# A graph attention stage whose ScalarE steps are lagged by one more unit

**Profiler page.** The page is one execution under the profiler, slowest core; times in us unless marked ns, Lnnn a source line. Parts: engine busy times, 40 slices in busy tenths (PEclk is TensorE's granted clock), DMA queues, the critical chain, the costliest instruction groups (busy, mean ns, idle before and its releaser), DMA issues. The chain is left out here.

```text
span 8452.2 us, 145588 instructions
## 1 busy us (share of the span) xinstructions
PE 5920.1 (70%) x31574; PEld 4136.8 (49%) x31574; DVE 5126.5 (61%) x14004; ACT 4320.3 (51%) x10294; POOL 5604.5 (66%) x4923
## 2 busy tenths in 40 slices
PE   0222227778787677687777778888677777699998
PEld 0222225666566455565555556666433333355554
DVE  1212214444444355687787767777666666599999
ACT  0000002234444355598888878888522222277777
POOL 0777777767777766466566644444366666599999
PEclk9555559999989788899999989999888888799999
DMA  9888866689999899988898889999522222244443
GB/s 317 297 286 290 294 229 205 212 266 320 328 332 336 233 239 243 246 261 261 261 277 265 272 249 307 306 308 309 178 68 74 77 80 79 79 144 147 147 147 122
DMA packets 1310954, 1920.99 MB, mean 227 GB/s; under 512 B 169869, under 2 KB 632177, under 8 KB 1310672
## 3 DMA queue, kind: packets, MB, share of 16 engines
q1 hardware_dynamic: 1098502, 1471.88, 51.1%
q0 software_dynamic: 150528, 289.36, 16.6%
q10 hardware_dynamic: 61690, 157.43, 5.1%
HBM read 1036.71 MB, written 929.20 MB: 233 GB/s over the span
## 5 line engine op out<-in xcount | busy, mean ns | idle before, releaser
L670 POOL DMA_INDIRECT hop_raw<-R,idx_g x784 | 839.8, 1071 | 469.4 <-issue 392.5
L679 POOL DMA_INDIRECT T<-hop_rows,idx_s x784 | 848.9, 1083 | 426.2 <-issue 217.8
L1652 POOL DMA_INDIRECT layer_raw<-R,idx_g x392 | 433.8, 1107 | 573.9 <-issue 564.3
L789 PE MATMUL ps<-ident,first_raw 128*128 128x128 f32 x392 | 109.0, 433 | 811.6 <-DMA first_raw<-in_x_dram,idx_g 811.6
L1890 POOL DMA_INDIRECT T<-att_rows,idx_s x392 | 390.7, 997 | 366.2 <-ACT att_rows L1986 263.7
L646 POOL DMA_INDIRECT edges_raw<-R,idx_g x392 | 430.3, 1098 | 208.8 <-issue 180.7
L670 POOL DMA_INDIRECT first_raw<-in_x_dram,idx_g x392 | 417.5, 1065 | 227.4 <-issue 124.0
L810 ACT COPY first_xt<-ps 128x512 f32<-128x512 f32 x98 | 57.4, 585 | 973.3 <-PE ps L789 973.3
L1881 POOL DMA_INDIRECT s_h<-xa,idx_t x392 | 409.3, 1044 | 185.4 <-issue 140.8
L2136 POOL TENSOR_TENSOR inv_root<-f_var,minus_half 128x12 f32<-128x12 f32 x204 | 478.2, 2344 | 56.6 <-DVE f_var L2277 56.6
L837 DVE COPY first_rows<-row_place 128x16 f32 (+1 forms) x98 | 18.3, 187 | 795.7 <-PE ps L796 795.7
(11 more groups left out here) (301 smaller groups left out, 20705.9 us busy)
## 6 DMA issues: line engine op xcount, KB each, us to landing
T<-fill SPq DMA_DIRECT2D x196, 512.0 KB
T<-fill ACTq DMA_DIRECT2D x196, 512.0 KB
hop_na<-T SPq DMA_DIRECT2D x392, 256.0 KB
layer_nag<-T SPq DMA_DIRECT2D x196, 512.0 KB
T<-fill ACTq DMA_DIRECT2D x196, 264.0 KB
hop_nag<-T SPq DMA_DIRECT2D x196, 264.0 KB
f_ag<-T SPq DMA_DIRECT2D x196, 264.0 KB
R<-edges_rows SPq DMA_DIRECT2D x196, 256.0 KB
```

The source lines that it names most:

```text
L670: nc.gpsimd.indirect_dma_start(raw[:, s, j, :], None, from_table[:, :], bass.IndirectOffsetOnAxis(ap=idx_g[:, s, j:j + 1], axis=0)).then_i ...
L679: nc.gpsimd.indirect_dma_start(to_table[:, :], bass.IndirectOffsetOnAxis(ap=idx_s[:, u % 4, j:j + 1], axis=0), rows_out[:, u % 4, j, :], None,
L789: last = nc.tensor.transpose(ps[s % 2][:, j * P:(j + 1) * P], raw[:, s, j, :], ident[:, :])
L1652: nc.gpsimd.indirect_dma_start(raw[:, s, j, :], None, R5[:, :], bass.IndirectOffsetOnAxis(ap=idx_g[:, s, j:j + 1], axis=0)).then_inc(q["ga ...
```

**Old kernel.**

| what | value |
|---|---|
| time, median of 3 runs | 8474.3 us (8468.12 to 8483.31) |
| the profiled execution | 8454.02 us |
| its span in the profile | 8452.2 us |
| PE, DVE, ACT, POOL busy in the whole span | 70%, 61%, 51%, 66% |
| attention: first and last copy of finished rows start | 6110.6 and 7331.2 us, 98 of them |
| such copies in the window 6200 to 7200 us | 77 |

**Task.**

```python
Q = (x @ Wq + bq).reshape(n, H, HD)
K = (x @ Wk + bk).reshape(n, H, HD)
V = (x @ Wv + bv).reshape(n, H, HD)
attn = jnp.sum(Q[dst] * K[src], axis=-1) * scale + edge_bias[edge_type]
mx = jax.ops.segment_max(attn, dst, num_segments=n)
ex = jnp.exp(attn - mx[dst])
sm = jax.ops.segment_sum(ex, dst, num_segments=n)
a = ex / (sm[dst] + 1e-16)
out = jax.ops.segment_sum(a[..., None] * V[src], dst, num_segments=n)
out = out.reshape(n, D) @ Wo + bo
```

**Change tried.** In ACT's step s the exponentials are those of unit s - 2 instead of s - 1, the widening of the reciprocals that of s - 4 instead of s - 3, and the copy of the finished rows that of s - 6 instead of s - 5; the two copies at the head of the step stay at unit s. POOL scatters unit s - 8 instead of s - 7 in its step s, and unrolls three steps of its loop ahead instead of two.

```diff
@@ POOL
-                            for name, lag in (("td", 4), ("sidx", 7), ("rows", 7)):
+                            for name, lag in (("td", 4), ("sidx", 8), ("rows", 8)):
                                 t.value(q[name], s - lag)
...
-                            u = s - 7
+                            u = s - 8
                             if t.valid(u):
                                 pool.wait_ge(s_tp, 4)
                                 t.passed(q["sidx"], u)
...
-                    turns(pool, ES, E_UNITS, body, lag=7)
+                    turns(pool, ES, E_UNITS, body, lag=8, lead=3)
@@ ACT
-                            u = s - 1
+                            u = s - 2
                             if t.valid(u):
                                 t.passed(q["diff"], u)
                                 nc.scalar.activation(fT[:, u % 4, :], fT[:, u % 4, :], ACT.Exp)
                                 nc.scalar.activation(eT[:, u % 4, :], eT[:, u % 4, :], ACT.Exp).then_inc(q["exp"][u], 1)
-                            u = s - 3
+                            u = s - 4
                             if t.valid(u):
                                 t.passed(q["rec"], u)
                                 t.passed(q["each"], u - 2)
...
-                            u = s - 5
+                            u = s - 6
                             if t.valid(u):
                                 t.passed(q["post"], u)
                                 t.passed(q["scat"], u - 4)
...
-                    turns(act, ES, E_UNITS, body, lag=5)
+                    turns(act, ES, E_UNITS, body, lag=6)
```

**Estimate beforehand.** The prediction took a loop of waits to bound the kernel before and POOL after; 205 us saved less about 10 of drain gave 8,474 - 195 = 8,280 us, 8 times in 10 between 8,235 and 8,345 us.

**Effect.** Run time went down by 2.8%.

The kernel after takes 8232.65 us (median of 4, 8227.94 to 8239.36) against 8472.29 us before in the same comparison: ratio 0.9716, 95% interval 0.9699 to 0.9733.

What follows compares the result with a forecast made beforehand.

Steps and rivals of the forecast that it cites:

- The loop: Attention stage: a loop of waits through ACT, PE and DVE, no engine, bounds at 13.0 us a unit; the change opens it.
- POOL as the new bound: Attention stage after the change: POOL's four gathers and four scatters, with gaps before each, bound at 10.6 to 10.8 us a unit.
- The start of the stage: Attention stage: about 2.3 us saved over some 90 units, 205 us; no separate gain was given for the start.
- The drain: End of the attention stage: one unit more of drain gives back about 10 us of the saving.
- the forecast's sum: Whole kernel: 8,474 - 195 = 8,280 us, from 205 us saved and about 10 given back.
- The clock: TensorE in the attention stage: staying at the lower clock gives 15.4 us a unit, about 8,690 us; slower overall had chance 0.04.

**Why the forecast had the way right and the size too small.**

**The main cause.** ACT works in order, and its step ended with a widening that waited for the reciprocal of the current DVE step; the copy that PE's next Q matmul needs stood behind it, and DVE's next step needed that matmul and the scores. This closed loop took 13.0 us a unit, while no engine was busy more than 9.4 us of it. Opening it is what gained. With all three shifts on ACT, and POOL's order left alone, the kernel took 8231.93 us, the same as with the whole change (8232.65 us), against 8457 us before beside it.

**The loop, right.** That a closed loop and no engine bounded was the forecast's first step. One scatter less a unit on the kernel before changed nothing (8454.08 against 8456.81 us), and POOL's wait grew from 2.7 to 4.3 us instead. The forecast saw the widening as the member to free, and the runs add that the exponentials must move with it: shifted alone they give nothing (ratio 1.0001), and without them the rest of the change costs 0.6% (8515.05 us): the widening then stands behind exponentials of the current DVE step, and PE waits for it (211.1 us in 800).

**POOL as the new bound at 10.6 to 10.8 us, right in the steady part.** From 6200 to 7000 us a unit takes 10.8 us, and POOL's issues and the 0.3 us ahead of each fill the window. One scatter less a unit takes 1.25 us off each of the last 84 turns (10.88 to 9.63 us) and the kernel to 8117.27 us. Behind this stands the Trainium skill, "DMA: Bandwidth & Descriptors", section "SWDGE vs HWDGE vs iDMA": for a DMA issued from GpSimd, software on its cores computes the descriptors. The trace agrees in that each issue kept POOL busy about 1 us while the DMA engines were busy 0.3 of the time.

**The start of the stage, put at nothing; this is the step that failed.** The forecast took 2.3 us a unit, the gain down to POOL's pace, for some 90 of the 98 units, 205 us, and gave the others no gain. DVE copies the gather indices of each unit once, and these 98 copies count the turns of the loop. Where POOL scatters, the rate was right: from the 14th index copy to the last, 84 turns, a unit took 13.11 us before and 10.88 us after, 187 us less in all. But the first 13 turns fell from 137.8 to 99.3 us, 38 us less, or 3 us each. After the change the stage begins at 6050.2 us and POOL issues its first scatter at 6112.8 us, so the price of eight issues a unit did not hold there. From the 5th to the 14th copy a turn took 8.4 us instead of 12.7, with DVE busy 73.68 of 75.70 us: DVE set that pace, and with one scatter less a unit the first 13 turns took the same 99.3 us. Together this is 226 us in place of 205, 21 us more.

**The drain, of the wrong sign.** One unit more of lag on ACT was to cost about 10 us at the end. From the last index copy to the next stage it took 83.6 us after against 86.1 us before, and 83.4 us with POOL's lag left as before. The reason is read from the code and was not tested: a larger lag renames the step in which ACT serves a unit, while DVE's and PE's lags, and the chain of the last unit, are unchanged. What does count at the end is POOL's list of scatters still to issue: with one less a unit this stretch took 69.8 us.

**What is left.** These two terms make 33 us, and 195 + 33 is the 228 us that the stage lost. With 228 us the forecast's sum would have been 8,246 us. The other 13 us lie outside the stage. In the profiled executions of the eight kernels the stage began anywhere from 6035.5 to 6057.8 us, though nothing ahead of it differs, and the kernel before took 8464.45 and 8456.81 us in two later comparisons, against the 8,474 us that the sum starts from. What moves these few us stays open.

**The clock, half seen.** The forecast named the clock only as a risk, and held that PE would have no gaps left. PE still stands 2.9 us a unit for gathered rows (235.0 us over 80), yet the granted clock rose from 0.82 to about 0.92. With the order of before and PE's gap filled by three repeated matmuls the clock rose to 0.93 and the kernel fell by 64 us, to 8400.15 us. So the lower clock was a part of what the closed loop cost: in some turns it lengthened the Q matmuls in it to 2 us from 1.1. The order is the larger part: at 0.93 with the old order a unit took 12.3 us, at 0.92 with the new one 10.8. How much the clock still costs after the change was not measured. That the clock rose when the gaps were filled agrees in direction with the Trainium skill, "TensorE: Matmul & The Clock Gate", section "Part 1: The HAM clock gate (the "warmup" mystery)": "the default state is throttled, and activity releases the throttle."

**What to carry to other kernels.**

Where no engine is full, follow one turn of the loop from engine to engine and look for an in-order queue in which a wait for the current turn stands ahead of work that the next turn needs; the largest wait on an engine need not be in the loop, and the waits for the current turn may all have to move behind it together: here moving the exponentials alone handed their wait on to the widening. The pace after the loop opens is that of the fullest engine, its issue gaps included. Price the start of such a stage apart from its steady part: there the engine that will bound may not have all its work yet, and another one sets the pace. A larger lag need not cost anything at the end: look whether it lengthens the chain of the last unit.

**What the runs showed of the hardware that was not expected.**

Filling an idle stretch of PE with repeated matmuls made the kernel 0.8% faster. The repeated matmuls took PE's busy time from about 144 to 171 us in 200 and its granted clock from 0.82 to 0.93.

The clock does not follow the length of a gap alone: behind gaps of 1.94 and 2.02 us in one trace the Q pair took 1.12 and 1.95 us, the upper and the lower level, and in before one Q pair behind a gap of 2.83 us (at 6715.88 us) took 1.12 us. In after the transposes behind a gap of 3.16 us took 0.66 us, at the upper level, but the Q pair 1.5 us later took 2.06 us, at the lower, with PE hardly idle in between.

POOL's issues are not of fixed length. The scatter issues took 0.994 us on average in before and 1.101 us in after, while the gathers fell from 1.052 to 1.006 us:

```profile
6711.54 0.95 POOL L1881 DMA_INDIRECT s_h<-xa,idx_t  x1 [0.31 <-issue]
6712.80 1.50 POOL L1890 DMA_INDIRECT T<-att_rows,idx_s  x1 [0.30 <-issue]
6714.60 1.00 POOL L1890 DMA_INDIRECT T<-att_rows,idx_s  x1 [0.30 <-issue]
```

The issue of 1.50 us ran while DVE did two scans from 6712.19 and 6713.38 us, each with its inputs in SBUF. That is no single case: of the 589 issues of after from 6200 to 7000 us, 101 overlap these two scans (sums and outputs) by more than 0.5 us, and 52 of them took over 1.2 us, against 26 of the other 488. In before it was the gathers that were long (42 of 245 took over 1.2 us, and none of 244 scatters), in after the scatters (56 of 296, beside 22 of 293 gathers). The Trainium skill, "SBUF — State Buffer", section "Summary: rules for kernel authors", says that where DVE has two SBUF inputs and a GpSimd operation reads SBUF, the second to issue waits until the first is done. The overlap fits that, but half of the issues beside the scans were not longer, and no run here moved only the scans, so the cause stays open. It matters here because POOL now sets the pace: four scatters of 1.101 instead of 0.994 us add 0.4 us a unit, and four gathers of 1.006 instead of 1.052 us take 0.2 us back.
